# A second scratch with 16 rows per piece, and xk written to both halves by ScalarE instead of doubled by TensorE

### Which function is being tuned?

```python
e = jnp.stack([tbl_f[ids[:, f]] for f in range(39)], axis=1)      # 2048 x 39 x 16
x0, xk = e, e
for idx, (W, b) in enumerate(params):                              # W: 39 x fk x 128
    z = relu(jnp.einsum('bhd,bkd,hks->bsd', x0, xk, W) + b[None, :, None])
    if idx != 2:
        xk = z[:, :64, :]          # goes on to the next layer
        direct.append(z[:, 64:, :])
    else:
        direct.append(z)
logit = jnp.sum(jnp.concatenate(direct, axis=1), axis=-1)          # 2048 x 256
h = jnp.concatenate([logit, dense_ctx], axis=1)
y = relu(relu(h @ W_top1 + b_top1) @ W_top2 + b_top2) @ W_top3
```

### What does the change do?

Partitions 0 to 63 of a product chunk now hold all rows of xk with one field, partitions 64 to 127 all rows with another. The weights are loaded in that order. ScalarE writes the 64 rows of xk twice, straight from one PSUM bank to both halves of another, and the matmul with the 0/1 matrix is gone. For each block, ten transfers from DRAM to DRAM write a second scratch, in which each piece stands in 16 rows, eight equal ones for each half; the loads of the pieces then read 16 rows, each for eight partitions. The very first loads read the first scratch, by halves. The field that stands alone has a load of its own, as before.

```diff
--- before.py
+++ after.py
@@ -50,6 +50,7 @@
 TURN_LAST = (FIELDS - TURNED_FIRST) * D_TILE
 TURNS = 2
 AHEAD = (FIELDS + 1) // 2
+FAN = 16
 
 WHOLE, ON_VECTOR, ON_POOL = "N", "V", "G"
 KINDS = {0: "GVNN", 1: "NGVGNGVGNN", 2: "NGVGNGVGNG"}
@@ -61,6 +62,7 @@
 HID1, HID2 = 512, 256
 GATHERS = (AHEAD, TURNED_FIRST - AHEAD, FIELDS - TURNED_FIRST)
 STORES = 16 * 3
+FANNED = 16 * 2 * PIECES
 SUMS_2 = TILES - 1
 
 
@@ -218,6 +220,7 @@
 
 
         x0t_dram = nc.dram_tensor("x0t_scratch", [BLOCKS, TILES, WRAPPED, COLS], fp32)
+        fan_dram = nc.dram_tensor("fan_scratch", [BLOCKS, PIECES, FAN, TILES, PIECE * COLS], fp32)
 
         ids_all = sb("ids_all", [P, BLOCKS, FIELDS], int32)
         ids_now = sb("ids_now", [P, FIELDS], int32)
@@ -274,8 +277,6 @@
 
         z = [ps(f"z_bank{n}", [P, COLS]) for n in range(2)]
         xk = [None, ps("xk1", [P, COLS]), ps("xk2", [P, COLS])]
-        xk_once = sb("xk_once", [P, COLS])
-        twice = sb("twice", [P, P])
         wt1_ctx = sb("wt1_ctx", [P, HID1])
         context_now = sb("context_now", [P, P])
         x0_stack_now = ps("x0_stack_now", [PAIR_ROWS, COLS])
@@ -309,6 +310,7 @@
         turned = sem("turned")
         turn_evac = sem("turn_evac")
         x0t_stored = sem("x0t_stored")
+        fanned = sem("fanned")
         pair_loaded = sem("pair_loaded")
         stack_ready = sem("stack_ready")
         bcast_loaded = [sem(f"bcast_loaded{k}") for k in range(PIECES)]
@@ -320,10 +322,8 @@
         product_ready = sem("product_ready")
         product_used = sem("product_used")
         z_evac = [sem(f"z{l}_evac") for l in range(3)]
-        xk_once_ready = [None, sem("xk1_once_ready"), sem("xk2_once_ready")]
         xk_ready = [None, sem("xk1_ready"), sem("xk2_ready")]
         w_twin_loaded = sem("w_twin_loaded")
-        twice_loaded = sem("twice_loaded")
         summed_10 = sem("summed_10")
         summed_2 = sem("summed_2")
         logits_ready = sem("logits_ready")
@@ -332,13 +332,33 @@
         y_ready, y_evac = sem("y_ready"), sem("y_evac")
         y_stored = sem("y_stored")
 
+        def source(i, row, q, dims):
+            at = x0t_dram[i, q, row, :]
+            return bass.AP(at.tensor, at.offset, dims)
+
+        def load_half(engine, i, q, k, half):
+
+            first = first_field(k)
+            n = min(PIECE, FIELDS - first - PIECE)
+            fields = x0_bcast[half * HALF:(half + 1) * HALF, k * PIECE:k * PIECE + n, :].rearrange("p c n -> p (c n)")
+            engine.dma_start(fields, source(i, first + half * PIECE, q, [[0, HALF], [1, n * COLS]]))\
+                .then_inc(bcast_loaded[k], 16)
+
+        def load_alone(engine, i, q):
+            engine.dma_start(x0_bcast[:, TWIN, :], source(i, ALONE, q, [[0, P], [1, COLS]]))\
+                .then_inc(bcast_loaded[0], 16)
+
+        def piece_of(k):
+
+            first = first_field(k)
+            return first, min(PIECE, FIELDS - first - PIECE) * COLS
+
         block = ctx.enter_context(nc.Block())
 
         @block.sync
         def _(sp):
             sp.dma_start(ids_all[:], t["ids"].rearrange("(i p) f -> p i f", p=P)).then_inc(ids_loaded, 16)
             sp.dma_start(ident[:], t["ident"]).then_inc(ident_loaded, 16)
-            sp.dma_start(twice[:], t["twice"]).then_inc(twice_loaded, 16)
 
             def store_x0t(i, pairs_used=None):
 
@@ -354,10 +374,6 @@
                 sp.dma_start(rows[whole:whole + TURN_LAST, :, :], x0t_last).then_inc(x0t_stored, 16)
                 sp.wait_ge(x0t_stored, STORES * (i + 1))
 
-            def source(i, row, q, dims):
-                at = x0t_dram[i, q, row, :]
-                return bass.AP(at.tensor, at.offset, dims)
-
             def load_pair(i, q):
 
                 bands = [[COLS, FIELDS], [PAIR_CHUNKS * COLS, BANDS], [1, PAIR_CHUNKS * COLS]]
@@ -366,23 +382,35 @@
                 sp.dma_start(x0_stack[:, :], source(i, 0, q, [[COLS, FIELDS], [0, BANDS], [1, COLS]]))\
                     .then_inc(pair_loaded, 16)
 
+            def fan_out(i):
+
+                for k in range(PIECES):
+                    first, run = piece_of(k)
+                    for half in range(2):
+                        to = fan_dram[i, k, half * (FAN // 2), 0, :]
+                        sp.dma_start(bass.AP(to.tensor, to.offset, [[TILES * PIECE * COLS, FAN // 2],
+                                                                    [PIECE * COLS, TILES], [1, run]]),
+                                     source(i, first + half * PIECE, 0, [[0, FAN // 2], [WRAPPED * COLS, TILES],
+                                                                         [1, run]])).then_inc(fanned, 16)
+
             def load_bcast(i, q, k):
 
-                first = first_field(k)
-                n = min(PIECE, FIELDS - first - PIECE)
-                pairs = x0_bcast[:, k * PIECE:k * PIECE + n, :].rearrange("p c n -> p (c n)")
-                sp.dma_start(pairs, source(i, first, q, [[0, HALF], [PIECE * COLS, 2], [1, n * COLS]]))\
-                    .then_inc(bcast_loaded[k], 16)
-                if n < PIECE:
-                    sp.dma_start(x0_bcast[:, TWIN, :], source(i, ALONE, q, [[0, P], [1, COLS]]))\
-                        .then_inc(bcast_loaded[k], 16)
+                _, run = piece_of(k)
+                at = fan_dram[i, k, 0, q, :]
+                fields = x0_bcast[:, k * PIECE:k * PIECE + run // COLS, :].rearrange("p c n -> p (c n)")
+                sp.dma_start(fields, bass.AP(at.tensor, at.offset, [[TILES * PIECE * COLS, FAN], [0, P // FAN],
+                                                                    [1, run]])).then_inc(bcast_loaded[k], 16)
 
             store_x0t(0)
             load_pair(0, 0)
             sp.wait_ge(w_made, 1)
             sp.wait_ge(w_twin_loaded, 16 * 2)
             for k in range(PIECES):
-                load_bcast(0, 0, k)
+                load_half(sp, 0, 0, k, 0)
+                load_half(sp, 0, 0, k, 1)
+                if k == 0:
+                    load_alone(sp, 0, 0)
+            fan_out(0)
             sp.wait_ge(product_ready, START_GROUPS)
             load_pair(0, 1)
 
@@ -406,7 +434,14 @@
                     for k in range(PIECES):
 
                         sp.wait_ge(product_ready, number(i, second[(k + 1) * PIECE // GROUP - 1]) + 1)
-                        load_bcast(*((i, q + 1) if q < TILES - 1 else (i + 1, 0)), k)
+                        to = (i, q + 1) if q < TILES - 1 else (i + 1, 0)
+                        if k == 0:
+                            load_alone(sp, *to)
+                            if q == TILES - 1 or is_first(i) and q == 0:
+                                sp.wait_ge(fanned, FANNED * (to[0] + 1))
+                        load_bcast(*to, k)
+                    if q == 2 and not last:
+                        fan_out(i + 1)
 
             loads(0)
             with sp.Fori(1, BLOCKS - 1) as i:
@@ -440,7 +475,6 @@
                                         product_hi[0:r, at, 0:group.n, :].bitcast(fp32), ALU.subtract)\
                     .then_inc(lo_ready[ON_POOL], 1)
 
-            nc.gpsimd.memset(xk_once[0:HALF, :], 0.0)
             nc.gpsimd.memset(wt1_ctx[:, :], 0.0)
             nc.gpsimd.memset(context_now[:, :], 0.0).then_inc(zeroed, 1)
 
@@ -511,9 +545,10 @@
                     for j in range(2):
                         first = first_field(k) + j * PIECE
                         n = min(PIECE, FIELDS - first)
-                        act.dma_start(w[j:P:2, k * PIECE:k * PIECE + n, :], by_field[:, first:first + n, :])\
+                        act.dma_start(w[j * HALF:(j + 1) * HALF, k * PIECE:k * PIECE + n, :],
+                                      by_field[:, first:first + n, :])\
                             .then_inc(cin_w_loaded, 16)
-                act.dma_start(w[1:P:2, TWIN, :], by_field[:, ALONE, :]).then_inc(cin_w_loaded, 16)
+                act.dma_start(w[HALF:P, TWIN, :], by_field[:, ALONE, :]).then_inc(cin_w_loaded, 16)
             for l in range(3):
                 act.dma_start(bias[l][:], t[f"b{l}"].rearrange("(p a) -> p a", a=1)).then_inc(bias_loaded, 16)
 
@@ -546,7 +581,7 @@
             act.wait_ge(w_made, 1)
             for layer in (1, 2):
                 at = place[layer, TWIN]
-                act.dma_start(w_hi[1:P:2, at, :].bitcast(fp32), w_lo[1:P:2, at, :].bitcast(fp32))\
+                act.dma_start(w_hi[HALF:P, at, :].bitcast(fp32), w_lo[HALF:P, at, :].bitcast(fp32))\
                     .then_inc(w_twin_loaded, 16)
 
             def evac_turn(i, half):
@@ -580,8 +615,10 @@
 
 
                 act.wait_ge(product_used, contracted)
-                nc.scalar.activation(xk_once[HALF:P, :], z_of(q)[0:HALF, :], ACT.Relu,
-                                     bias=bias[layer][0:HALF, :]).then_inc(xk_once_ready[layer + 1], 1)
+                for half in range(2):
+                    last = nc.scalar.activation(xk[layer + 1][half * HALF:(half + 1) * HALF, :], z_of(q)[0:HALF, :],
```

(26 more changed lines are left out.)

### What does the profiler show before the change?

One profiled execution on the slowest core, in us unless ns is written; L12 is line 12 of the kernel. 1 busy time (PEld: TensorE's weight loads), 2 busy tenths in 40 slices (PEclk: granted clock), 3 DMA queues, 4 the chain that ended last, 5 costly groups with the idle time before them and its releaser, 6 DMA issues.

```text
span 2568.2 us, 31923 instructions
## 1 busy us (share of the span) xinstructions
PE 2464.2 (96%) x8896; PEld 1603.3 (62%) x8896; DVE 2233.3 (87%) x2009; ACT 1294.4 (50%) x1504; POOL 2137.2 (83%) x1303
## 2 busy tenths in 40 slices
PE   0799999999999999999999999999999999999998
PEld 0466666666666666666666666666666666666665
DVE  1799898998889988899898889889899898989986
ACT  1454544554555555555545455545555545445543
POOL 6899898888889888898888889888898888887654
PEclk9999999999999999999999999999999999999999
DMA  4645554644645545654544645535555545645532
GB/s 97 252 163 214 201 207 155 214 183 163 227 167 188 217 148 199 229 182 163 215 182 177 229 154 192 225 131 217 212 177 184 195 181 200 226 147 201 223 118 76
DMA packets 119864, 477.24 MB, mean 186 GB/s; under 512 B 22981, under 2 KB 55254, under 8 KB 79515
## 3 DMA queue, kind: packets, MB, share of 16 engines
q1 hardware_dynamic: 90640, 466.58, 48.4%
q0 software_dynamic: 19968, 5.15, 2.1%
q10 hardware_dynamic: 9163, 4.64, 0.7%
HBM read 468.49 MB, written 7.74 MB: 185 GB/s over the span
## 4 chain that ended last, share of the span: by engine, by line
POOL 55%; PE 22%; issue 21%; DVE 1%; DMA 1%; ACT 0%; POOLq 0%; DVEq 0%; SPq 0%; ACTq 0%
POOL product_lo L439 38%; POOL gathered_x L431 17%; PE z_bank L867 8%; PE z_bank L843 4%; PE z_bank L880 4%; PE z_bank L882 4%; PE xk L835 1%; DVE products L730 1%; PE side L899 0%; DMA x_stack<-x0t_scratch 0%; PE side L907 0%; POOL ids_now L426 0%; DMA ids_all<-in_ids 0%; ACT product_hi L576 0%; PE side L829 0%
## 5 line engine op out<-in xcount | busy, mean ns | idle before, releaser
L439 POOL TENSOR_TENSOR product_lo<-products,product_hi 128x1024 fp32r<-128x1024 f32 (+1 forms) x640 | 1522.3, 2397 | 265.3 <-ACT product_hi L576 256.1
L730 DVE TENSOR_TENSOR products<-xk,x_bcast 128x1024 f32<-128x1024 f32 x1024 | 1210.7, 1212 | 104.1 <-issue 44.8
L576 ACT CAST product_hi<-products 128x1024 fp32r<-128x1024 f32 (+1 forms) x640 | 671.9, 1050 | 846.3 <-DVE products L730 804.9
L867 PE MATMUL z_bank<-products,w_whole 128*128 128x512 f32 (+1 forms) x2176 | 1025.1, 593 | 3.0 <-DVE products L730 3.0
L880 PE MATMUL z_bank<-product_hi,w_hi 128*128 128x512 f32 (+1 forms) x1920 | 852.9, 454 | 31.0 <-ACT product_hi L576 29.4
L843 PE MATMUL z_bank<-product_lo,w_hi 128*128 128x512 f32 (+1 forms) x1920 | 728.0, 460 | 4.2 <-POOL product_lo L439 4.2
L431 POOL DMA_INDIRECT gathered_x<-in_tbl,ids_now x624 | 609.0, 976 | 143.9 <-issue 131.5
L882 PE MATMUL z_bank<-product_hi,w_lo 128*128 128x512 f32 (+1 forms) x1792 | 704.5, 393 | 0.0
L867 PEld LDWEIGHTS z_bank<-products,w_whole 128*128 128x128 f32 (+1 forms) x2176 | 408.0, 189 | 308.1 <-issue 260.7
L843 PEld LDWEIGHTS z_bank<-product_lo,w_hi 128*128 128x128 f32 (+1 forms) x1920 | 360.0, 189 | 218.3 <-issue 139.5
L880 PEld LDWEIGHTS z_bank<-product_hi,w_hi 128*128 128x128 f32 (+1 forms) x1920 | 361.6, 188 | 186.2 <-issue 79.4
(11 more groups left out here) (35 smaller groups left out, 557.5 us busy)
## 6 DMA issues: line engine op xcount, KB each, us to landing
x_bcast<-x0t_scratch SPq DMA_DIRECT2D x256, 1024.0 KB, 6.0
x_pair<-x0t_scratch SPq DMA_DIRECT2D x64, 1638.0 KB
x_bcast<-x0t_scratch SPq DMA_DIRECT2D x64, 768.0 KB, 4.7
x_bcast<-x0t_scratch SPq DMA_DIRECT2D x64, 256.0 KB, 4.6
x_stack<-x0t_scratch SPq DMA_DIRECT2D x64, 234.0 KB
gathered_x<-in_tbl,ids_now POOLq DMA_INDIRECT x624, 3.3
x0t_scratch<-x0t SPq DMA_DIRECT2D x16, 256.0 KB
x0t_scratch<-x0t SPq DMA_DIRECT2D x16, 160.0 KB
```

The lines of the kernel that those rows point to most:

```text
L439: nc.gpsimd.tensor_tensor(product_lo[0:r, at, 0:group.n, :], product_of(i, group, group.c, group.n), product_hi[0:r, at, 0:group.n, :].bit ...
L576: nc.scalar.copy(product_hi[0:r, at, 0:group.n, :], product_of(i, group, group.c, group.n))\
L730: last = nc.vector.tensor_tensor(product_of(i, group, c, n), a.unsqueeze(1).broadcast_to([r, n, COLS]), b, ALU.mult)
L867: last = nc.tensor.matmul(z_now, w_whole[0:r, place[which, c], :], product_of(i, group, c, 1)[:, 0, :], start=(c == 0), stop=(ends and lat ...
```

### How long did it take before?

| | |
|---|---|
| median of three runs | 2579.4 us |
| the profiled execution, its own time | 2570.21 us |
| its span in the profile | 2568.2 us |
| TensorE busy (PE) | 2464.2 us, 96% |
| VectorE busy (DVE) | 2233.3 us, 87% |
| GpSimd busy (POOL) | 2137.2 us, 83% |
| ScalarE busy (ACT) | 1294.4 us, 50% |
| mean granted TensorE clock | 0.998 of full speed |
| moved by DMA | 477.24 MB |

### Faster or slower?

Slower: a run takes 10.2% more time than it did.

The changed kernel takes a median of 2836.54 us (2833.32 to 2846.47, four runs) against 2576.91 us for the kernel before, a ratio of 1.1017 with a 95% interval of 1.0979 to 1.1055. The prediction was 2489 us, faster. The profiled execution has a span of 2837.5 us.

What follows compares the result with a forecast made beforehand. The prediction took TensorE to bound the kernel where the change acts: 2579 us, less 110 us of doublings, plus 20 us of new stalls, nothing for copies and loads, gave about 2489 us, range 2464 to 2535 us.

Steps and rivals of the forecast that it cites:

- the term for the second scratch: Piece loads and copies: about 41 MB written and 41 MB read added to 466.58 MB, counted as nothing.
- The warning case: Copies or 16-row reads delay each block's loads 10 us or more: 160 us, near 2630 us; slower by over 0.5%: 0.07.
- TensorE's saving: On TensorE: 128 doublings removed, 0.86 us each, 110 us, all on the path.
- new stalls: VectorE's second-layer products start up to 0.7 us later behind ScalarE's direct rows: 0.3 us per tile, 20 us in all.
- ScalarE had room for its writes: On ScalarE: half idle before the change, it gains 128 writes of 0.68 us.

### Why was the prediction wrong?

The main cause of the slowdown is the form of the loads. The change fetches each piece with a DRAM access of 16 rows, each repeated for eight partitions, where the kernel before used 64 repeats of a pair of rows. Both move 1,024 KB in 128 packets of 8 KB to 128 partitions, but the median packet takes 574 ns instead of 309, and a load lands 15.0 us after its issue instead of 6.0. VectorE waits 327.7 us for these loads instead of 5.0 us, and the kernel takes 2836.5 us instead of 2576.9 us. With nothing altered but the form, to one level of 128 repeats of a single row (which gives half of the partitions the wrong field), and with all copies into the second scratch left in, the kernel took 2568.2 us, its loads landed after 7.3 us, and the queue's busy share fell from 68.1% to 53.3%. With the 16-by-8 form kept and the rows under it exchanged, so that the eight packets of each outer step read eight different rows, it took 2841.0 us (one run).

Point by point:

- The step that failed is the term for the second scratch. The prediction saw that the loads were waited for 4.6 us only, and so counted nothing for the copies and the new reads. It took bytes and packets for the cost of a transfer and carried the old landing time over to a new access. At the measured rates (395 to 407 GB/s before, 240 to 251 after) the loads of a tile's 5.2 MB went from 13 to about 21 us, an estimate; that is 8 us for each of 64 tiles, of which VectorE had to wait out some 5 us.
- The warning case was named, "reads from 16 rows" with it, but given a small chance and the wrong size. It let the loads of each block be late, 10 us for each of 16 blocks, and ended near 2630 us. (That is 2469 + 160; on the forecast of 2489 us it would be 2649.) It is every load of every tile that is late, and the kernel took 2836.5 us.
- The copies, the other half of that warning, are not what is slow: with only the first block copied the kernel took 2839.4 us (one run), so leaving out 15 of 16 blocks' copies won nothing.
- Where the rows lie in DRAM does not matter at these pitches: 40 KB apart it took 2840.8 us and 48 KB apart 2842.1 us (one run). Nor how many different rows a load reads: the zeroth layer's load reads 117 different places, 118 KB, about as much as the slow loads' 128 KB, and moves 27 bytes per ns in a packet, against 14 in theirs. Nor does reading the same place again and again: two transfers by halves that alternate between two copies of a row took 2898.9 us, and with one copy 2894.6 us.
- Loads to 64 neighbouring partitions are slow as well. The first pieces of the changed kernel come that way, at 216 to 231 GB/s against 396 to 399 GB/s, and the two kernels with all loads by halves just named are the slowest of all.
- Why the form matters these runs do not show. The trace doesn't tell which of the 16 engines takes which packet, nor which engine writes which partition; where an expectation says what one engine reads in its packets one after the other, that is the author's assumption. What is measured is the rates: the loads by halves ran at 0.54 to 0.58 of the rate of the pairs (216 and 231 against 399 and 396 GB/s), and those with an outer level of 16 at about 0.6 (240 to 251 against 395 to 407 GB/s).
- TensorE's saving was also mis-sized. Without any change to the loads, with only ScalarE's double write and the doublings gone (the fields then meet other weights than theirs), the kernel took 2544.7 us against 2573.9 us: 29 us, where the prediction had 110 us less 20 us of new stalls, 90 us. The sum of new stalls was too small. In the profile of that kernel TensorE is busy for 2388.3 us instead of 2464.2, only 76 us less, and idle for 155.6 us instead of 104.0, 52 us more. ScalarE's second write is not the reason: VectorE's wait for ScalarE's direct rows, where the prediction placed the new stalls, went from 140.6 to 114.3 us.
- In the changed kernel the granted clock fell as well. Its mean is 0.958, and TensorE is busy for 2464.7 us, against 0.989 and 2388.3 us in the kernel with pair loads from its start. How much of the lost time this is by itself no run tells.

Some of TensorE's new idle time can be seen directly. These are its waits (matmuls only, 100 to 2500 us; us in total, times, longest) in the kernel before, in which ScalarE's cast is L576 and GpSimd's subtraction L439,

```profile
PE z_bank L880 <- ACT product_hi L576: 13.1, 13, 2.3
PE z_bank L843 <- POOL product_lo L439: 2.6, 13, 0.3
```

and in the kernel with pair loads from its start, in which they are L604 and L467:

```profile
PE z_bank L904 <- ACT product_hi L604: 40.2, 15, 3.9
PE z_bank L867 <- POOL product_lo L467: 22.9, 38, 0.7
```

These rows grew by 47 of the 52 us. Thirteen of the waits for ScalarE, 2.0 to 3.9 us each, come one in a block, just after VectorE has stood still for 3.5 to 4.1 us without a releaser that the profile knows. VectorE stands so once in a block in the kernel before too, at the end of its loop body; there TensorE mostly had enough queued work to bridge it. And each of the thirteen is followed by a dip of the granted clock, here in stretches of 4 us (window, length, busy us of PE, PEld, DVE, ACT, POOL, then granted clock, DMA share, GB/s):

```profile
1000.00:1004.00 4.00, 3.31 (x11) 1.75 (x11) 1.22 (x1) 0.00 (x0) 2.15 (x2) 1.00 0.86 334
1004.00:1008.00 4.00, 1.13 (x4) 0.49 (x3) 2.97 (x3) 1.55 (x2) 0.50 (x1) 0.99 0.06 25
1008.00:1012.00 4.00, 4.00 (x12) 2.81 (x12) 4.00 (x5) 2.76 (x4) 4.00 (x2) 0.59 0.00 0
1012.00:1016.00 4.00, 4.00 (x15) 2.64 (x14) 4.00 (x4) 3.11 (x3) 3.83 (x4) 1.00 0.02 2
```

After a stretch with 1.13 us of matmuls in 4 us, the mean granted clock of the next 4 us is 0.59 of full speed; from 1007.9 to 1011.3 us it is 0.50. The kernel before has no such dip between 100 and 2500 us, though TensorE waits there for 2.3 us once (until 394.0 us) and for 2.2 us once (until 1632.9 us). Over the whole span the mean clock is 0.989 instead of 0.998, which is, as an estimate, (0.011 x 2543.9) - (0.002 x 2568.2) = 23 us of work at full speed. It is part of the 34 us by which the fall of TensorE's busy time stayed short of the 110 us; the other 11 us are not explained. The chain of waits in that kernel lies on GpSimd for 58% and in gaps between instructions for 20%, as it did before the change (55% and 21%). How much a faster GpSimd would give back was not tried and stays open.

What was right: the traffic of the copies as such is cheap, and ScalarE had room for its writes. That a doubling holds TensorE for 0.86 us, 110 us in all, is borne out in part: 76 us of busy time and the 23 us of clock together are 99 us.

The kernel with all copies and fast loads has a ratio of 0.9992 to the kernel before, the one without copies 0.9917, so the copies cost about 0.75% or 19 us (10 to 28 us by the two intervals). Most of that arises once and not at each block. Both kernels load their first pieces by halves. Counted from VectorE's first product of the first layer, its eleventh starts 42.8 us later with the copies and 31.5 us later without: the ten copies of the first block are issued ahead of the next tile's zeroth-layer loads, and ScalarE waits up to 24.5 us for one of these instead of 13.5 us.

### What carries over to other kernels?

A transfer's cost is not given by its bytes and its packets: when the levels of its access change, or the range of partitions it writes, time the new form alone before counting the old landing time. Here loads to 128 partitions with an outer level of 64 in the DRAM access moved 395 to 407 GB/s, with an outer level of 16 they moved 240 to 251 GB/s, about 0.6 of that, and loads to 64 neighbouring partitions 216 to 231 GB/s, little more than half. And when the busiest engine is relieved and two others stand within 14% of it, count on a fraction of the saving (here 29 of 110 us) and look at what the busiest engine's queue used to hide, such as a stall at each turn of a loop.

### What did the runs show of the hardware that was not expected?

- Loads of equal bytes, packets and destination: 15.0 us to landing and 574 ns for a packet of 8 KB with 16 rows of eight repeats, 7.3 us and 309 ns with 128 repeats of one row. The DMA share doesn't tell the slow loads from fast ones (1.03 with 240 GB/s in the changed kernel, 1.03 with 395 GB/s in the kernel before); only the GB/s beside it do.
- A load in which all 128 packets read one 8 KB row is no slower for it: the median packet of 8 KB takes 309 ns, as with the pairs of rows.
- A gap of 2.0 to 3.9 us in TensorE's work, once in a block, was followed each of 13 times by a stretch of 3.4 us at a granted clock of 0.50; in the kernel before two gaps of 2.3 and 2.2 us were not, with 1.00 in the 4 us after them. Over the whole span the mean clock was 0.989 instead of 0.998.
